# Three selective scans: the gate's products placed between the second B and C, the sums of D and u placed among the scans, and the third direction's input made two steps up

**Trace summary.** The page is one execution under the profiler, slowest core; times in us unless marked ns, Lnnn a source line. Parts: engine busy times, 40 slices in busy tenths (PEclk is TensorE's granted clock), DMA queues, the critical chain, the costliest instruction groups (busy, mean ns, idle before and its releaser), DMA issues.

```text
span 250.3 us, 3139 instructions; the slowest of 8 cores (248.0 to 250.3 us)
## 1 busy us (share of the span) xinstructions
PE 197.7 (79%) x1071; PEld 122.4 (49%) x1071; DVE 191.1 (76%) x277; ACT 141.2 (56%) x235; POOL 128.7 (51%) x93
## 2 busy tenths in 40 slices
PE   5899984489899998967689576087774769999993
PEld 4788763366465673221215353054442559755420
DVE  2669999444887366995869999299999998595972
ACT  2099700038799534867589653399754873435730
POOL 5239688503676300294496999368766675211000
PEclk9999999989999999985555959659999799998899
DMA  5789000000000000000060002500000000000000
GB/s 117 100 233 221 3 0 1 8 0 5 0 3 1 4 0 0 3 0 0 0 151 17 0 0 48 122 0 0 0 4 1 0 0 0 3 0 0 0 0 12
DMA packets 7308, 6.61 MB, mean 26 GB/s; under 512 B 4628, under 2 KB 5720, under 8 KB 7160
## 3 DMA queue, kind: packets, MB, share of 16 engines
q1 hardware_dynamic: 7144, 6.36, 11.4%
q10 hardware_dynamic: 144, 0.01, 0.1%
HBM read 4.20 MB, written 0.07 MB: 17 GB/s over the span
## 4 chain that ended last, share of the span: by engine, by line
PE 35%; DVE 27%; issue 19%; ACT 9%; DMA 3%; SPq 3%; POOL 1%; DVEq 0%; ACTq 0%; POOLq 0%
PE ps L433 33%; DVE ps L889 11%; DVE arena L889 9%; DVE arena L1165 3%; PE ps L579 2%; DMA arena<-arena 2%; DMA arena<-in_wdef 1%; ACT arena L1327 1%; ACT arena L1350 1%; SPq L374 1%; ACT arena L1436 1%; DVE arena L1087 1%; DVE arena L1105 1%; SPq L424 1%; POOL arena L1536 1%
## 5 line engine op out<-in xcount | busy, mean ns | idle before, releaser
L1533 POOL TENSOR_TENSOR arena<-arena 128x512 f32<-128x512 f32 (+4 forms) x64 | 112.9, 1770 | 83.5 <-DVE arena L1165 21.3
L433 PE MATMUL ps<-arena 128*32 128x128 f32 (+6 forms) x374 | 68.8, 400 | 8.5 <-DVE arena L889 6.4
L433 PE MATMUL ps<-arena,sel_bc 96*128 96x512 bf16 x96 | 34.6, 485 | 30.0 <-DVE arena L1165 18.2
L1165 DVE TENSOR_TENSOR_SCAN arena<-arena,ps 128x1024 f32<-128x1024 f32 x23 | 52.6, 2286 | 7.2 <-ACT arena L1436 4.6
L433 PEld LDWEIGHTS ps<-arena 128*128 128x128 f32 (+4 forms) x374 | 38.7, 161 | 28.0 <-issue 13.9
L433 PEld LDWEIGHTS ps<-cst,arena 128*128 128x128 f32 (+1 forms) x248 | 32.7, 165 | 8.0 <-issue 5.3
L889 DVE TENSOR_TENSOR ps<-arena,ps 128x1024 f32<-128x1024 f32 (+1 forms) x27 | 31.9, 1181 | 5.9 <-PE ps L433 3.0
L433 PE MATMUL ps<-cst,arena 128*128 128x128 f32 (+2 forms) x248 | 36.1, 299 | 0.0
L433 PEld LDWEIGHTS ps<-arena,sel_bc 96*128 96x128 bf16 x96 | 8.4, 110 | 50.9 <-DVE arena L1165 19.8
L1436 ACT ACTIVATE arena<-arena,a_neg 128x1024 f32<-128x1024 f32 x23 | 26.4, 1146 | 10.8 <-DVE arena L1165 10.6
L1466 ACT ACTIVATE arena<-ps 128x1024 f32<-128x1024 f32 x24 | 24.5, 1021 | 3.9 <-PE ps L433 3.7
(11 more groups left out here) (155 smaller groups left out, 213.7 us busy)
## 6 DMA issues: line engine op xcount, KB each, us to landing
arena<-arena SPq DMA_DIRECT2D x8, 256.0 KB, 4.3
arena<-in_bias SPq DMA_DIRECT2D x1, 1280.0 KB, 8.7
cst<-in_cst SPq DMA_DIRECT2D x1, 387.5 KB, 4.9
sel_bc<-in_sel_bc SPq DMA_DIRECT2D x1, 384.0 KB
grid<-in_grid SPq DMA_DIRECT2D x1, 384.0 KB, 6.7
arena<-in_woff SPq DMA_DIRECT2D x4, 72.0 KB, 3.3
xh<-in_xh SPq DMA_DIRECT2D x1, 192.0 KB, 3.3
sel_xy<-in_sel_xy SPq DMA_DIRECT2D x1, 192.0 KB, 6.8
```

The lines of the kernel that those rows point to most:

```text
L433: return pe.matmul(o, l, r, start=start, stop=stop, **k)
L1165: ve.tensor_tensor_scan(states, decay, add, 0.0, ALU.mult, ALU.add).then_inc(S("scan"), 1)
L1533: return gp.tensor_tensor(o, a, b, op)
```

**Timings so far.**

| What | Value |
|---|---|
| Median of 3 runs | 252.37 us (251.94 to 252.59) |
| The profiled execution's own time | 252.09 us |
| Its span, core 3 (the slowest; the cores take 248.0 to 250.3) | 250.3 us |
| Busy: TensorE / VectorE / ScalarE / GpSimd | 79% / 76% / 56% / 51% |
| Scan (L1165), mean of 23 | 2286 ns |
| Inject (L889), one, from 165 us on | 1.22 us |
| Decay (L1436), mean of 23 | 1146 ns |
| Copy of C (L1466), mean of 24 | 1021 ns |
| Product by C on GpSimd (L1533, 128x1024), one | 2.35 us |
| Share of D and u on GpSimd (L1605), one | 1.7 to 1.9 us |
| Granted TensorE clock, 112 to 127 us | 0.50 |
| Granted TensorE clock, 127 to 153 us | 0.67 |
| Granted TensorE clock, 165 to 204 us | 0.91 |

**Reference program.**

```python
def mamba_dir(xz, conv_w, conv_b, x_proj_w, dt_w, dt_b, A_log, Dp):
    x, z = jnp.split(xz, 2, axis=1)
    x = silu(causal_conv1d(x, conv_w, conv_b))
    x_dbl = jnp.einsum('rd,bdl->brl', x_proj_w, x)
    dt_raw, Bm, Cm = ...                      # 2, 16 and 16 rows
    delta = jax.nn.softplus(jnp.einsum('dr,brl->bdl', dt_w, dt_raw) + dt_b[None, :, None])
    A = -jnp.exp(A_log)
    y = selective_scan(x, delta, A, Bm, Cm)   # h = h*exp(delta*A) + delta*x*B;  y = sum over n of h*C
    y = y + Dp[None, :, None] * x
    return y * silu(z)
...
y = y_f + y_b + y_s                           # forward, reversed, sliced order
out = jnp.einsum('od,bdl->blo', out_proj_w, y)
```

**Patch.**

- The two products of the gate are issued between B and C of the second step; they were issued after C of that step.
- The step sizes of the second direction: `exp` and `1 +` on ScalarE, and the rounding on VectorE, go ahead of the scans; the logarithm stays in the first step. `decay` of the first step and the copy of delta times u change places.
- The third direction's: exponential and logarithm after step 2 instead of 3 (counted from 0), the rounding before scan 4 instead of 5, GpSimd's three operations after steps 4, 5 and 5 instead of 5, 6 and 7.
- The five GpSimd operations that sum D and u go behind steps 6 and 7 of the first direction and 0, 1 and 2 of the second; the TensorE products that take them go to steps 4 to 7 of the second direction instead of 2 to 5.
- The splits of B and C into high and low parts for the next direction: `mid` after steps 3 and 5 instead of 2 and 5, `low` after step 4 of the first and 3 of the second direction, instead of 4 and 2.
- The selection matrix and `split` have 128 rows instead of 96, the new ones zero (a memset on GpSimd, and a load of 512 KB in place of 384 KB); the matmuls of D and u take 128 rows instead of 64, and one in the last layer 128 instead of 32. Two more filler matmuls run ahead of the scans.

```diff
@@ -154,7 +154,7 @@
         w_out = sb("w_out", [P, P])
-        sel_bc = sb("sel_bc", [BC_ROWS, 2, NI, P], BF16)
+        sel_bc = sb("sel_bc", [P, 2, NI, P], BF16)
         w_conv = sb("w_conv", [3 * C, 3, XY_ROWS])
@@ -240,7 +240,7 @@
         cv.at = 16400
-        split = cv(DIRS, T, dt=BF16, rows=BC_ROWS)
+        split = cv(DIRS, T, dt=BF16)
@@ -315,9 +315,10 @@
-        MID_AFTER, LOW_AFTER = (2, 5), ((0, 4), (1, 2))
-        LOG_AFTER, ROUND_BEFORE = 3, {1: 1, 5: 2}
-        LESS_AFTER, DELTA_AFTER, DU_AFTER = 5, 6, 7
+        MID_AFTER, LOW_AFTER = (3, 5), ((0, 4), (1, 3))
+        LOG_AFTER, ROUND_BEFORE = 2, 4
+        LESS_AFTER, DELTA_AFTER, DU_AFTER = 4, 5, 5
+        SKIP_FROM = 4
         Y01_AFTER = 2
@@ -687,7 +688,7 @@
             bc_rows(2, 4)
-            keep_busy(4, 7)
+            keep_busy(6, 7)
@@ -709,6 +710,7 @@
                 if n == 0:
+                    pe.wait_ge(S("rows_left"), 1)
                     pe.wait_ge(S("lo"), k + 1)
@@ -725,6 +727,10 @@
                     on_both(DU, DU_BANKS)
+                if (k, n) == (0, 1):
+                    gate_rows()
+                if k == n == 0:
+
                     pe.wait_ge(S("hi"), DIRS)
@@ -762,23 +768,21 @@
                 rows = slice(DI * h, DI * h + DI)
-                mm(ps[:, 6 + h, P * c:P * c + DI], skip_sum[rows, P * c:P * c + P], ident[rows, rows], start=False, stop=False, skip_group_check=True)
+                mm(ps[:, 6 + h, P * c:P * c + DI], skip_sum[:, P * c:P * c + P], ident[:, rows], start=False, stop=False, skip_group_check=True)
...
                 spread(0, n)
-                if n == 1:
-                    gate_rows()
             for k in range(DIRS):
...
                         spread(*divmod(k * NI + n + AHEAD, NI))
-                    if k == 1 and 2 <= n < 2 + QUADS:
-                        if n == 2:
+                    if k == 1 and SKIP_FROM <= n < SKIP_FROM + QUADS:
+                        if n == SKIP_FROM:
                             pe.wait_ge(S("skip_sum"), 1)
-                        skip(2 * (n - 2))
-                        skip(2 * (n - 2) + 1)
+                        skip(2 * (n - SKIP_FROM))
+                        skip(2 * (n - SKIP_FROM) + 1)
                     if (k, n) == (DIRS - 1, 0):
@@ -866,7 +870,7 @@
             for h in range(2):
-                mm(ps[C * h:C * h + MINE, 2, :], ident[0:C, 0:MINE], x3r[0:C].rearrange("p (a e n) -> p e a n", a=2, e=2)[:, h],
+                mm(ps[C * h:C * h + MINE, 2, :], ident[:, 0:MINE], x3r.rearrange("p (a e n) -> p e a n", a=2, e=2)[:, h],
                    stop=False, skip_group_check=True)
@@ -1138,6 +1142,7 @@
             take_rest(2, 4, "hi", 3)
+            round_e(ORDER[1], 2)
@@ -1167,8 +1172,8 @@
                     inject(k, n)
-                    if k == 0 and n in ROUND_BEFORE:
-                        round_e(ORDER[ROUND_BEFORE[n]], ROUND_BEFORE[n] + 1)
+                    if (k, n) == (0, ROUND_BEFORE):
+                        round_e(ORDER[2], 3)
                     scan(k, n)
@@ -1379,7 +1384,7 @@
                 ac.wait_ge(S("bc"), n)
-                ac.activation(sliced(dr, split[:, dr]), from_pixels(dr, bank2(bank)[0:BC_ROWS]), ACT.Copy).then_inc(S("hi"), 1)
+                ac.activation(sliced(dr, split[0:BC_ROWS, dr]), from_pixels(dr, bank2(bank)[0:BC_ROWS]), ACT.Copy).then_inc(S("hi"), 1)
@@ -1393,9 +1398,11 @@
-            def log_dt(dr, n):
+            def one_more(dr, n):
                 ac.wait_ge(S("e_dt"), n)
                 ac.activation(one_e[:, dr], steps[:, dr, DU], ACT.Identity, bias=1.0).then_inc(S("one_e"), 1)
+
+            def log_dt(dr, n):
                 ac.wait_ge(S("one_e"), n)
@@ -1406,6 +1413,7 @@
             exp_dt(0, 1)
+            one_more(0, 1)
             log_dt(0, 1)
@@ -1414,6 +1422,8 @@
             hi(2, 4, 3)
+            exp_dt(1, 3)
+            one_more(1, 2)
             own.sync()
@@ -1452,15 +1462,15 @@
                 for n in range(NI):
-                    if (k, n) != (0, 1):
-                        decay(k, n)
                     if k == n == 0:
...
                         copy_first(DU, DU_BANKS)
+                        decay(0, 0)
                         copy_first(DELTA, DELTA_BANKS)
+                        log_dt(ORDER[1], 2)
                         decay(0, 1)
-                        exp_dt(ORDER[1], 3)
-                        log_dt(ORDER[1], 2)
+                    elif (k, n) != (0, 1):
+                        decay(k, n)
                     ac.wait_ge(S("c_rep"), k * NI + (n + 1))
@@ -1468,6 +1478,7 @@
                         exp_dt(ORDER[2], 2)
+                        one_more(ORDER[2], 3)
                         log_dt(ORDER[2], 3)
@@ -1580,6 +1591,10 @@
+            gp.wait_ge(S("proj"), 2)
+            gp.memset(split[BC_ROWS:P], 0.0).then_inc(S("rows_left"), 1)
+            gp.wait_ge(S("rows_left"), 1)
+
             def low(dr, n):
@@ -1605,15 +1620,6 @@
             low(0, 1)
-            gp.wait_ge(S("u"), DIRS)
-            own(skip_share(0, skip_sum))
-            own(skip_share(1, skip_part))
-            own.sync()
-            own(tt(skip_sum, skip_sum, skip_part, ALU.add))
-            own.sync()
-            own(skip_share(2, skip_part))
-            own.sync()
-            tt(skip_sum, skip_sum, skip_part, ALU.add).then_inc(S("skip_sum"), 1)
             relu_less(ORDER[1], 2)
@@ -1630,14 +1636,27 @@
                         tt(hc_ring[:, n % RING], hs_ring[:, n % RING], c_ring[:, n % RING], ALU.mult).then_inc(S("hc"), 1)
+                    if (k, n) in LOW_AFTER:
+                        low(ORDER[LOW_AFTER.index((k, n)) + 1], LOW_AFTER.index((k, n)) + 2)
                     if k == 0 and n == LESS_AFTER:
...
                         input_of(2)
-                    if (k, n) in LOW_AFTER:
-                        low(ORDER[LOW_AFTER.index((k, n)) + 1], LOW_AFTER.index((k, n)) + 2)
+                    if (k, n) == (0, 6):
+                        own(skip_share(0, skip_sum))
+                    if (k, n) == (0, 7):
+                        own(skip_share(1, skip_part))
+                    if (k, n) == (1, 0):
+                        own.sync()
+                        own(tt(skip_sum, skip_sum, skip_part, ALU.add))
+                    if (k, n) == (1, 1):
+                        own.sync()
+                        own(skip_share(2, skip_part))
+                    if (k, n) == (1, 2):
+                        own.sync()
+                        tt(skip_sum, skip_sum, skip_part, ALU.add).then_inc(S("skip_sum"), 1)
@@ -1673,9 +1692,9 @@
     one = np.uint16(0x3F80)
-    r = np.arange(BC_ROWS)
+    r = np.arange(P)
     which, state = r // NS % 2, r % NS
-    sel_bc = ((which[:, None, None, None] == np.arange(2)[None, :, None, None])
+    sel_bc = (r < BC_ROWS)[:, None, None, None] & ((which[:, None, None, None] == np.arange(2)[None, :, None, None])
               & (state[:, None, None, None] == (NI * (p // DI)[None, None, None, :] + np.arange(NI)[None, None, :, None])))
@@ -1686,7 +1705,7 @@
         "cst": np.concatenate([block[n] for n in CST], 1).astype(np.float32),
-        "sel_bc": sel_bc.reshape(BC_ROWS, -1) * one, "sel_xy": sel_xy.reshape(XY_ROWS, -1) * one,
+        "sel_bc": sel_bc.reshape(P, -1) * one, "sel_xy": sel_xy.reshape(XY_ROWS, -1) * one,
         "grid": np.stack([pix // C, pix % C], 2).reshape(XY_ROWS, T).astype(np.float32),
```

**Effect.** The kernel now needs 2.7% less time.

The changed kernel takes 245.32 us (244.94 to 245.87) against 252.16 us before, a ratio of 0.9734 with a 95% interval of 0.9701 to 0.9768: 6.8 us faster, where 4.1 us was forecast. The profiled execution took 244.94 us; the page shows its slowest core, 5.

The account below looks back on a forecast made before the run. VectorE was taken to bound the scans, in rounds of 3.54 us, with gains only in two earlier idle gaps: about 3.5 us and 0.6 us. So 252.37 - 4.1 gave 248.3 us, range 246.7 to 250.2.

Parts of the forecast that it names:

- The third direction's input: Ahead of the third scan of the second direction: making this input two steps earlier was to gain about 3.5 us.
- the 4.60 us wait: VectorE's idle gap ahead of the second direction's third scan; some 1 us of it was expected to stay.
- The stage ahead of the first scan: Before the scans: no gain counted; one VectorE rounding moves into idle time there, where it was to cost nothing.
- The gate: Ahead of the third state's inject, a 3.02 us gap: its products were to fill TensorE's idle 2.90 us, gaining 0.6 us.
- that third scan: First direction's third step: expected only 0.8 us earlier, of which log work moved to that step takes back some.
- GpSimd's load: Sums of D and u among the scans: five operations, some 7.5 us, putting GpSimd up to about 7 us behind.
- the strongest way to the other side: Second direction: GpSimd frees slots late, scans wait, both gains are more than paid, 253.5 us; chance of slower 0.06.
- the ring: Four slots between GpSimd and the scans, said to bear some 9 us of GpSimd falling behind.
- Spreads over 128 rows instead of 96: Spreads of B and C: same columns and not awaited, so no time was counted for them.

**Why the prediction was right in direction and too small.**

The kernel went from 252.16 to 245.32 us, 6.8 us faster. 4.1 us was forecast, with a range that ended at 246.7 us. The main cause of the gain is that the third direction's input is made earlier (3.25 us of it). The forecast was too small because the sums of D and u also made room where they left, ahead of the first scan, which was priced at nothing (2.40 us for that stage).

Three parts were put back, each alone: with the third direction's input at its old place the kernel took 250.11 us, with the sums of D and u at theirs 247.39 us, with the gate's products at theirs 246.29 us. The losses, 4.8, 2.1 and 1.0 us, add up to about 7.8 us and not to 6.8 us, as the first of them holds 1.56 us that comes from the sums' new place (below).

- **The third direction's input (forecast 3.5 us, measured 3.25 us).** This is the main cause. Its copies to the other layout were issued at 153.66 us in the kernel before and at 145.90 us in the one after, and the scan that waits for them came 4.81 us after the one before it instead of 8.06 us (means of the 8 cores). The prediction said that about 1 us of the 4.60 us wait would stay; 1.55 us stayed on the slowest core, where 7.7 us and not the expected 7 us passed from the issue of the copies to their use. With the old place put back the kernel lost even 4.8 us, as one share of D and u (1.58 us) then ran ahead of this input.
- **The stage ahead of the first scan (forecast nothing, measured 2.40 us).** This is the step that failed. The prediction priced the sums of D and u only where they go, on GpSimd among the scans, and not where they leave. There they ran beside VectorE's chain of roundings, sums and products that makes the first direction's input, and that chain sets the first scan. Its product of delta and u took 1.34 us with the sums beside it and 0.68 us without, its rounding 1.52 or 1.88 us against 0.93 or 1.28 us. With the sums alone put back, these durations came back (1.35, and 1.59 or 1.94 us), the first scan moved 1.80 us later on the mean core and the kernel took 2.1 us more. On cores where GpSimd's split of B and C began at the same time the first scan moved 1.63 us, which is what the rounding (0.66 us), a sum of delta (0.30 us) and the product (0.67 us) lost together. On the slowest core of the kernel before the product began at 111.15 us beside a GpSimd operation that ended at 111.94 us, and it ended 0.55 us after that. The Trainium skill, "SBUF — State Buffer", section "Who interferes with whom", says that a VectorE instruction with two SBUF inputs contends with a GpSimd instruction that reads SBUF, and that one with at most one SBUF input doesn't, outside the modes in which VectorE uses both ports. The traces agree: operations with one input in PSUM took 1.21 us beside GpSimd and without it, and the scans that GpSimd worked beside without a pause took 2.29 us as the others did. Not each operation from SBUF became longer, though: of the two sums of delta beside GpSimd one kept 0.69 us and one took 0.99 us.
- **The fillers (part of the same 2.40 us).** Filler matmuls have a result that nobody uses; they keep TensorE from standing idle ahead of the doubling products, which spread the first direction's input over all partitions. Of the 0.6 us of that stage which the sums do not explain, two more fillers explain a part, and only while the sums are there. With the sums back and four fillers instead of six the first scan came another 0.41 us later, and five cores of eight had a doubling product at 2.05 to 2.08 us instead of 1.13 us, after TensorE had been idle for about 2.2 us. With four fillers and the sums away, idle for about 1.2 us, all cores kept 1.13 us, and the time (244.87 us) can't be told from that of the changed kernel. About 0.2 us of this stage is left unexplained. It shows in the same products: in the kernel before the second one took 1.42 to 2.08 us on all eight cores, while with the sums back and four fillers three cores kept 1.13 us.
- **The gate (forecast 0.6 us, measured 1.0 us when put back, 1.7 us as the sum of its stages).** The mechanism held, the size was too small. The third scan came 1.57 us sooner after the second, the logarithm at its new place took 0.27 us back, and the rounding moved out of the first steps gave 0.41 us, which the prediction had left out. With the gate alone put back the kernel took 1.0 us more and the gap went back to 6.57 us. The mis-sized term is that third scan, expected 0.8 us earlier with the gate's products at the half clock, 3.78 us. On the two cores where they still took 3.78 us it came 0.78 us sooner after the second (5.84 against 6.62 us); on the other six they took 2.53 to 3.54 us, a part of it at the higher clock, and the gap was 4.16 to 5.16 us. So the 0.8 us came out where the clock was the one that the prediction took, and most cores had a higher one. What raised it there was not singled out. Every run with the gate at its new place has cores with shorter products; with it put back they took 3.77 or 3.78 us on all eight.
- **GpSimd's load (forecast as the strongest way to the other side, with 253.5 us).** It did fall behind: 17.16 us without a pause from 161.09 us on, with a product by C ending up to 6.6 us after its scan, where 2.4 us is the least. But 13 scans in a row kept their distance (46.05 us, 46.06 before); the ring bore it, as forecast.
- **Spreads over 128 rows instead of 96 (forecast nothing).** With the spreads over 96 rows again the kernel took 244.82 us, within the noise of 245.32 us.

The means of the stages give 3.25 + 2.40 + 0.41 + 1.57 - 0.27 + 0.02 = 7.4 us for a mean core. Another 0.3 us comes from behind the last scan (41.38 against 41.08 us), and 0.3 us was lost ahead of the table load, which is no more than that time differs between the runs with one part back (103.24 to 103.85 us). So the mean core gained 7.4 us in the two profiled executions, and the time of the slowest core 6.8 us. The difference behind the last scan isn't explained: five cores of the kernel before had a granted clock of 0.96 there and took 41.5 to 41.7 us, three had 1.00 and took 41.0 us. In the kernel after and the six runs with parts put back the clock was 0.98 to 1.00, and 52 of 56 cores took 41.0 to 41.1 us; four took 41.4 to 41.5 us.

**What to carry to other kernels.**

When work moves, price the place it leaves as well as the place it goes to: look up which operations of other engines ran beside it there, and whether the same operation is shorter elsewhere in the trace. GpSimd work that nobody waits for isn't free beside a VectorE chain of SBUF-only operations that sets the pace (0.68 against 1.34 us here); put beside scans that read PSUM, the same work cost nothing here (scan 5 to 9 took 14.17 against 14.16 us, scan 10 to 23 took 46.05 against 46.06 us). And an input that passes through a DMA has to be finished a whole transfer earlier than its reader: 1.58 us of other work put ahead of it on its engine came back as 1.56 us of waiting.

**What the runs showed of the hardware.**

- With the sums of D and u ahead of the scans, 12 filler instructions (six matmuls, 1.60 us) and then 1.35 to 1.72 us of idle time left both doubling products at 1.13 us on seven cores of eight; 8 of them (1.16 us) and then 2.16 us of idle time left one at 2.05 to 2.08 us on five of eight, and the other three, idle for 1.8 us, had 1.13 us. The length of the idle time alone doesn't decide it: in the kernel before, with 8 of them, four cores had been idle for 1.73 us, and their second product took 1.93 to 2.06 us.
- The gate's four instructions took 3.78 us at a granted clock of 0.50 and 1.98 us at 1.00. At their new place the clock there differs from core to core within one execution, and the distance from the second scan to the third follows it: 5.84 us at 3.78 us, 5.16 us at 3.54 us, 4.77 us at 3.14 us and 4.16 us at 2.53 us in the changed kernel, and 3.51 to 3.59 us, next to no wait, on the six cores of the runs with other parts put back where they took 1.98 us.
- The granted clock from 127 to 153 us rose from 0.67 - 0.77 to 0.87 - 0.95 over the cores. The rows of the spreads aren't its cause: with 96 of them it was 0.85 to 0.94. From scan 5 to 9, which lie in this stretch, the scans kept 14.16 and 14.17 us all the same, as VectorE sets the pace there. With the other parts put back it was 0.83 to 0.96, so what raised it was not singled out.
